# A gated attention and feed-forward block on one core: loads reordered, batch 1's scaling moved, logits in column groups

## The chip, the cores and the metric

The kernel runs on one core of a Trainium2 chip. The metric is the device time of one execution in microseconds (us). The kernel before was run three times: 215.27, 215.66 and 215.71 us, median 215.66. PE in the rows is TensorE, ACT ScalarE, DVE VectorE, POOL GpSimd and SP SyncE.

## The reference

Four batches of 512 positions with 512 features. First a product with a context, both operands rounded to an FP8 grid with one scale for the whole tensor; then a feed-forward part with eight low-rank experts that a softmax weighs.

```python
def quant(x):                      # one amax over all four batches
    scale = 448.0 / max(abs(x).max(), 1e-12)
    return fp8_e4m3(clip(x * scale)) / scale
# x, ctx: (4, 512, 512); U: (8, 512, 64); V: (8, 64, 512)
x = x + tanh(g_xattn) * (quant(layernorm(x)) @ quant(ctx) + mask)
y = layernorm(x)
h = relu(y @ W1 + b1)
alpha = softmax(h @ W2 + b2)       # (4, 512, 8)
vy = einsum('krd,bsd->bskr', V, y)
x = x + tanh(g_ffn) * einsum('bsk,kdr,bskr->bsd', alpha, U, vy)
```

## The kernel before

Each engine has its own program, in which the order of the work is written out by hand; semaphores join them. T = C = E = 4 tiles of 128, K = 8 experts, R = 64, B = 4 batches.

*Head.* SyncE's queue issues the loads in this order: x of batches 0 and 1 (in halves), ctx 0, x 2, W1, x 3, V, ctx 1, ctx 2, U in four pieces (packets of 256 bytes), ctx 3, and then b2, b1 and W2. VectorE takes moments and, once ScalarE has normalised, maxima of x (x_max, L633) and of ctx (ctx_max, L637). The four maxima of ctx are joined in all_max(1), spread over the partitions by a TensorE transpose (spread, L969), and scales(1) makes the quantisation scale of ctx. Nothing can be quantised ahead of it. Meanwhile the weights are split into a high and a low f16 part: TensorE turns a block (turn_weight, L979), ScalarE takes the high part (hi_chunk, L450), TensorE computes the rest (rest_of_weight, L986 and L987), ScalarE takes the low part (lo_chunk, L454). sum_abs (L441) gives the scale of each weight. keep_warm (L966) are filler products.

*Quantising.* For each half of a batch's x and ctx ScalarE writes two passes (scale_half): magic, the absolute value times a constant (L460), and the scaled value in place (L462). VectorE then does shift (L687) and to_grid (L699), 128x1024 each, which gives xq and cq in f16.

*Batch 0* goes through with finer steps than the others: add_attn (L708) adds the product to x, attn_moments and pair_norms give the norm for a pair of tiles, ScalarE's norm_pair (L473) writes y, TensorE turns it, hi_pair (L479) takes the high part, VectorE's lo_y_turned (L745) the low part. hidden_first and hidden_part (TensorE) make h, relu_half (L484) writes it to hT.

*Every batch* then has: logits (logit_products, L1075), 16 f32 products with eight columns each, that are slipped between f16 products; softmax_down and softmax_up on VectorE with exp_low (L494) on ScalarE between; v_products (three f16 passes, L956, L958 and L960); weigh (L786), hi_z on ScalarE (L500), lo_z on VectorE (L794), a DMA transpose of z (turn_z, L305); o_products (the same L956 to L960) and add_ffn (L807), then the store. In the loop over batches 1 to 3 TensorE runs hidden(b), attend(b+1) with the logits of b between, v_products(b), o_products(b). Beside z the engines prepare y of batch b+1: norm_x1 on ScalarE, lo_y on VectorE, turn_y in SyncE's queue.

## Time and profile before

| | |
|---|---|
| median of 3 runs | 215.66 us |
| profiled execution | 215.46 us, span 213.7 us |
| TensorE busy | 181.8 us (85%) |
| VectorE busy | 145.8 us (68%) |
| ScalarE busy | 111.5 us (52%) |
| GpSimd busy | 49.9 us (23%) |
| chain that ended last | PE 53%, DVE 17%, SP's queue 14%, DMA 8%, ACT 4% |
| VectorE waited for logits (L1075) | 16.6 us, three times |
| ScalarE waited for weigh (L786) | 20.0 us, 14 times |

The page cuts the span in 40 slices of 5.3 us; a digit is the busy share in tenths. TensorE is at 9 from the twelfth slice on with few exceptions; VectorE is at 9 in the head and between 80 and 105 us. DMA is full in the first six slices. The chain of waits names, in order of time, what released each step; where it changes the engine, the timeline of that engine shows how long it had waited.

### The profile page before, as it was taken

Reading aid. Unit: us, or ns where it says so; the run is one execution under the profiler, and the core shown is the slowest. Engines: PE = TensorE matmul, PEld = TensorE weight load, DVE = VectorE, ACT = ScalarE, POOL = GpSimd, SP = SyncE. Lnnn points to the kernel's source line nnn. Section 1 sums busy time; section 2 is a strip of 40 time slices with the busy share of each in tenths; the row PEclk is TensorE's granted clock in tenths of the full one; section 3 lists DMA queues with packets and bytes.
Section 4 is the critical chain, followed back from the end, with each engine's and each line's share of the span. In section 5 each row is a group of like instructions: output and inputs, shape, how many; then the busy total and the mean of one; then the engine's idle time right before and its main releaser. Section 6 shows DMA issues by size and latency. Waiting matters only on the chain.

```text
span 213.7 us, 2983 instructions
## 1 busy us (share of the span) xinstructions
PE 181.8 (85%) x1107; PEld 112.5 (53%) x1107; DVE 145.8 (68%) x268; ACT 111.5 (52%) x152; POOL 49.9 (23%) x92
## 2 busy tenths in 40 slices
PE   0480437499999989888999999899999999999994
PEld 0220436387976766333888544344764444484443
DVE  0799997799949699979967665895676561005623
ACT  2089978699897742459648947212114731212200
POOL 3178969541000000050035230004513000000000
PEclk9999996889999999999999999999999999999999
DMA  3899999000050220458940047982004884000752
GB/s 98 341 387 387 386 300 269 1 3 2 0 52 0 52 49 11 87 77 168 222 126 3 0 94 151 140 211 93 0 3 78 166 181 165 3 0 0 140 156 101
DMA packets 50417, 25.14 MB, mean 118 GB/s; under 512 B 43105, under 2 KB 43361, under 8 KB 50401
## 3 DMA queue, kind: packets, MB, share of 16 engines
q1 hardware_dynamic: 50112, 24.93, 46.6%
q8 instruction: 9, 0.15, 0.3%
q14 instruction: 6, 0.05, 0.1%
q10 hardware_dynamic: 290, 0.01, 0.1%
HBM read 11.57 MB, written 4.19 MB: 74 GB/s over the span
## 4 chain that ended last, share of the span: by engine, by line
PE 53%; DVE 17%; SPq 14%; DMA 8%; ACT 4%; issue 2%; DVEq 0%
PE prod L956 14%; PE prod L958 14%; PE prod L960 14%; SPq L273 6%; PE side L997 5%; DMA zT<-z 4%; DMA cx<-in_ctx 3%; PE side L1075 3%; SPq L246 2%; DVE cq L699 2%; DVE cx L687 2%; SPq L242 2%; PE prod L986 2%; DVE bn L713 2%; DVE cx L786 2%
## 5 line engine op out<-in xcount | busy, mean ns | idle before, releaser
L387 POOL TENSOR_TENSOR x<-x,tmask 128x512 f32<-128x512 f32 x16 | 19.9, 1268 | 38.6 <-DVE cq L699 38.5
L960 PE MATMUL prod<-yT,W_lo 128*128 128x256 f16 (+1 forms) x88 | 27.4, 312 | 0.0
L958 PE MATMUL prod<-yT,W_hi 128*128 128x256 f16 (+1 forms) x88 | 27.4, 312 | 0.0
L956 PE MATMUL prod<-yT,W_hi 128*128 128x256 f16 (+1 forms) x88 | 27.4, 312 | 0.0
L956 PE MATMUL prod<-UT_hi,zT 128*128 128x512 f16 (+1 forms) x64 | 23.9, 373 | 2.6 <-DMA zT<-z 2.6
L958 PE MATMUL prod<-UT_lo,zT 128*128 128x512 f16 (+1 forms) x64 | 23.9, 373 | 0.0
L960 PE MATMUL prod<-UT_hi,zT 128*128 128x512 f16 (+1 forms) x64 | 23.9, 373 | 0.0
L956 PE MATMUL prod<-VT_hi,yT 128*128 128x512 f16 x56 | 21.2, 379 | 0.7 <-DVE x L708 0.7
L960 PE MATMUL prod<-VT_hi,yT 128*128 128x512 f16 x56 | 21.2, 379 | 0.0
L958 PE MATMUL prod<-VT_lo,yT 128*128 128x512 f16 x56 | 21.2, 379 | 0.0
L1075 PEld LDWEIGHTS side<-W,hT 128*128 128x128 f32 x128 | 19.7, 189 | 2.3 <-ACT hT L489 0.6
L500 ACT ACTIVATE z<-cx 128x512 f16<-128x512 f32 x16 | 10.0, 628 | 20.0 <-DVE cx L786 20.0
L489 ACT ACTIVATE hT<-prod,b,wdown 128x512 f32<-128x512 f32 x8 | 6.2, 779 | 25.8 <-PE prod L960 25.8
L794 DVE TENSOR_TENSOR z<-cx,z 128x512 f16<-128x512 f32 x16 | 11.1, 692 | 10.5 <-ACT z L500 10.5
L1075 PE MATMUL side<-W,hT 128*128 128x8 f32 x128 | 17.5, 223 | 0.0
L997 PE MATMUL side<-cq,xqT 128*128 128x512 f16 x52 | 15.7, 378 | 0.2 <-DVE cq L699 0.2
L365 POOL TENSOR_SCALAR ve<-mv 128x4 f32<-128x4 f32 x7 | 1.4, 193 | 60.8 <-DVE mv L718 53.2
L708 DVE SCALAR_TENSOR_TENSOR x<-side,undo_a,x 128x512 f32<-128x512 f32 x13 | 9.6, 744 | 8.3 <-PE side L997 8.2
L807 DVE SCALAR_TENSOR_TENSOR x<-prod,undo_o,x 128x512 f32<-128x512 f32 x15 | 11.0, 747 | 5.8 <-PE prod L960 5.8
L625 DVE BATCH_NORM_STATS2 bn<-x 128x6 f32<-128x512 f32 x16 | 10.1, 681 | 7.0 <-DMA x<-in_x 6.8
L1098 PE MATMUL prod<-magic,ones 1*128 1x512 f32 x8 | 7.2, 1073 | 8.3 <-DMA magic<-in_mask_Bx1xS_ff 8.3
L484 ACT ACTIVATE hT<-prod,b,wdown 128x256 f32<-128x256 f32 x16 | 9.0, 568 | 9.8 <-PE prod L960 8.2
(150 smaller groups left out, 389.0 us busy)
## 6 DMA issues: line engine op xcount, KB each, us to landing
out<-x SPq DMA_DIRECT2D x15, 256.0 KB, 2.4
x<-in_x SPq DMA_DIRECT2D x6, 512.0 KB, 8.1
cx<-in_ctx SPq DMA_DIRECT2D x3, 1024.0 KB, 14.2
cx<-in_ctx SPq DMA_DIRECT2D x2, 512.0 KB, 9.5
hT<-in_L_ffn_W SPq DMA_DIRECT2D x1, 1024.0 KB, 13.3
x<-in_x SPq DMA_DIRECT2D x1, 1024.0 KB, 15.3
yT<-in_L_ffn_V SPq DMA_DIRECT2D x1, 1024.0 KB, 14.1
zT<-in_L_ffn_U SPq DMA_DIRECT2D x4, 256.0 KB, 9.5
```

The costliest lines, as they stand in the source:

```text
L273: sp.dma_start(U_raw4[:, c], U_in[:, c * P:(c + 1) * P, :].rearrange("k p r -> p k r"))\
L387: g.tensor_tensor(xt, xt, tmask[:, b, :], ALU.add).then_inc(mask_added, 1)
L500: nc.scalar.activation(hi_of(z16, t), z_tile(b, t), ACT.Copy).then_inc(z_hi_ready, 1)
L625: link(v.bn_stats(bn[:, b, t, :], x[:, b * T + t, :]))
L708: v.scalar_tensor_tensor(xt, attend_bank(b, t)[:, :], undo_a[:, :], xt, ALU.mult, ALU.add)\
L794: v.tensor_tensor(lo_of(z16, t), z_tile(b, t), hi_of(z16, t), ALU.subtract).then_inc(z_lo_ready, 1)
L807: v.scalar_tensor_tensor(xt, F[t][:, :], undo_o[:, :], xt, ALU.mult, ALU.add)\
L956: mm(dst, a_hi(c), m_hi(c), start=(c == 0), stop=False)
L958: mm(dst, a_hi(c), m_lo(c), start=False, stop=False)
L960: last = mm(dst, a_lo(c), m_hi(c), start=False, stop=(c == 3))
L997: last = mm(attend_bank(b, t)[:, :], xqT[:, t, c, :], cq[:, c, :], start=(c == 0), stop=(c == C - 1))
L1075: last = mm(logit_bank(b, t), hT[:, c, t * P:(t + 1) * P], W2[:, c, :], start=(c == 0), stop=(c == C - 1))
```

## The change

Five things are changed.

1. ctx 3 is issued ahead of U. U's sum of absolutes is taken in two halves, as its pieces land; ScalarE takes all four high parts of V before them, and TensorE does V's rests 1 to 3 before it spreads the maximum of ctx.
2. The two gates are loaded as single numbers; a TensorE product spreads them over the partitions.
3. x of batch 1: GpSimd writes the scaled value, ScalarE only magic (magic_x1). GpSimd also takes the low parts of z(0,0) and z(0,1).
4. The logits of batches 1 to 3: W2 is padded with zeros to 32 columns. Chunk c of W2 is the stationary operand, hT the moving one with 512 columns, and the result goes to partitions 32c to 32c+31 of one bank. ScalarE copies the bank (take_lparts), and four f32 products with a 0/1 matrix (pick) add the four parts and turn them.
5. ScalarE's passes are ordered anew around batch 1, and in the loop z stands ahead of the norm and y of the next batch on ScalarE, VectorE and in SyncE's queue.

```diff
@@ sync
             load_ctx(1)
             load_ctx(2)
+            load_ctx(3)
             for c in range(C):
                 sp.dma_start(U_raw4[:, c], U_in[:, c * P:(c + 1) * P, :].rearrange("k p r -> p k r"))\
-                  .then_inc(w_loaded[2], 16)
-            load_ctx(3)
+                  .then_inc(u_begun if c < 2 else w_loaded[2], 16)
...
             for b in range(1, B):
-                turn_z(b, 0)
-                for t in range(1, T):
+                for t in range(T - 1):
                     turn_z(b, t)
-                    if b + 1 < B:
-                        turn_y(b + 1, t - 1)
                 if b + 1 < B:
-                    turn_y(b + 1, T - 1)
+                    turn_y(b + 1, 0)
+                turn_z(b, T - 1)
+                if b + 1 < B:
+                    for t in range(1, T):
+                        turn_y(b + 1, t)
@@ gpsimd
+            for h in range(2):
+                half = xn[:, 1, h * HW:(h + 1) * HW]
+                g.tensor_scalar(half, half, qscale[:, 0:1], 1.0, ALU.mult, ALU.mult).then_inc(x1_scaled, 1)
...
+            for t in range(2):
+                pool.wait_ge(z_ready, t + 1)
+                pool.wait_ge(z_hi_ready, t + 1)
+                g.tensor_tensor(lo_of(z16, t), z_tile(0, t), hi_of(z16, t), ALU.subtract).then_inc(z0_lo_ready, 1)
@@ scalar
+            def magic_x1(h):
+                act.wait_ge(xq_ready, h + 1)
+                act.wait_ge(x1_scaled, h + 1)
+                nc.scalar.activation(magic[:, 0, h * HW:(h + 1) * HW], xn[:, 1, h * HW:(h + 1) * HW], ACT.Abs,
+                                     scale=KEEP4).then_inc(x_scaled, 1)
...
+            def take_lparts(b):
+                act.wait_ge(lparts_ready, b)
+                nc.scalar.activation(lparts[:, :], G[3][:, :], ACT.Copy).then_inc(lparts_out, 1)
@@ vector
                 softmax_up(b)
-                if ahead:
-                    gather_moments(b + 1, range(T)).then_inc(moments1_ready, 1)
-                weigh(b, 0)
-                lo_z(b, 0)
-                for t in range(1, T):
+                for t in range(T):
                     weigh(b, t)
                     lo_z(b, t)
-                    if ahead:
-                        lo_y(b + 1, t - 1)
+                    if ahead and t >= 2:
+                        lo_y(b + 1, t - 2)
@@ tensor
+            def logit_groups(b):
+                for _ in range(4):
+                    yield
+                pe.wait_ge(relu_ready, chunks_before(b + 1))
+                for c in range(C):
+                    last = mm(G[3][c * Q:(c + 1) * Q, :], W2[:, c, :], hT[:, c, :], start=True, stop=True)
+                last.then_inc(lparts_ready, 1)
+                for _ in range(4):
+                    yield
+                pe.wait_ge(lparts_out, b)
+                for t in range(T):
+                    last = mm(logit_bank(b, t), lparts[:, t * P:(t + 1) * P], pick[:, :], start=True, stop=True)
+                    if t == T - 1:
+                        last.then_inc(logits_ready, 1)
+                    yield
...
-            rest_of_weight(1, V_block, 1, VT_hi, vt_hi_ready, vt_rest)
-            pe.wait_ge(w_summed, 3)
-            spread(G[2][:, 2 * P:3 * P], wsum[:, 2:3]).then_inc(wtop_spread, 1)
+            for c in range(1, C):
+                rest_of_weight(1, V_block, c, VT_hi, vt_hi_ready, vt_rest)
             pe.wait_ge(amax_ready[1], 1)
             spread(G[1][:, 0:P], amax2[:, 1:2]).then_inc(amax_spread[1], 1)
-            for c in (2, 3):
-                rest_of_weight(1, V_block, c, VT_hi, vt_hi_ready, vt_rest)
+            pe.wait_ge(w_summed, C)
+            for h in range(2):
+                spread(G[2][:, (2 + h) * P:(3 + h) * P], wsum[:, 2 + h:3 + h]).then_inc(wtop_spread, 1)
```

The order of ScalarE around batch 1's quantising, before (relu_half is L484, magic L460, scaled values L462, norm_pair L473, hi_pair L479):

```order
L484 ACTIVATE hT<-prod,b,wdown 128x256 x2
L460 ACTIVATE magic<-xn,qscale 128x1024
L462 ACTIVATE xn<-xn,qscale 128x1024
L484 ACTIVATE hT<-prod,b,wdown 128x256 x2
L460 ACTIVATE magic<-cx,qscale 128x1024
L462 ACTIVATE cx<-cx,qscale 128x1024
L473 ACTIVATE cx<-x,nmr,rstd 128x512 x2
L460 ACTIVATE magic<-cx,qscale 128x1024
L462 ACTIVATE cx<-cx,qscale 128x1024
L479 ACTIVATE yT<-prod 128x4x128 x2
```

and in the changed kernel (relu_half is L530, magic of x L508, magic of ctx L492, scaled values L497, norm_pair L519, hi_pair L525):

```order
L530 ACTIVATE hT<-prod,b,wdown 128x256 x2
L508 ACTIVATE magic<-xn 128x1024
L530 ACTIVATE hT<-prod,b,wdown 128x256
L492 ACTIVATE magic<-cx,qscale 128x1024
L530 ACTIVATE hT<-prod,b,wdown 128x256
L497 ACTIVATE cx<-cx,qscale 128x1024
L492 ACTIVATE magic<-cx,qscale 128x1024
L519 ACTIVATE cx<-x,nmr,rstd 128x512 x2
L525 ACTIVATE yT<-prod 128x4x128 x2
L497 ACTIVATE cx<-cx,qscale 128x1024
```

The scaled values of x (xn) are gone from ScalarE, and the last scaled ctx moved from ahead of hi_pair to behind it.

VectorE between the norm of batch 0's second pair and the first softmax, before (shift L687, to_grid L699, lo_y_turned L745):

```order
L735 SCALAR_TENSOR_TENSOR nmr<-mv,rstd 128x2
L699 SCALAR_TENSOR_TENSOR xq<-magic,xn 128x1024
L687 SCALAR_TENSOR_TENSOR xn<-magic,xn 128x1024
L745 TENSOR_TENSOR yT<-prod,yT 128x4x128 x2
L699 SCALAR_TENSOR_TENSOR xq<-magic,xn 128x1024
L687 SCALAR_TENSOR_TENSOR cx<-magic,cx 128x1024
L699 SCALAR_TENSOR_TENSOR cq<-magic,cx 128x1024
L687 SCALAR_TENSOR_TENSOR cx<-magic,cx 128x1024
L699 SCALAR_TENSOR_TENSOR cq<-magic,cx 128x1024
L766 TENSOR_TENSOR logit<-side,b 128x16
```

and in the changed kernel (shift L748, to_grid L760, lo_y_turned L806):

```order
L796 SCALAR_TENSOR_TENSOR nmr<-mv,rstd 128x2
L748 SCALAR_TENSOR_TENSOR xn<-magic,xn 128x1024
L760 SCALAR_TENSOR_TENSOR xq<-magic,xn 128x1024
L748 SCALAR_TENSOR_TENSOR cx<-magic,cx 128x1024
L806 TENSOR_TENSOR yT<-prod,yT 128x4x128 x2
L760 SCALAR_TENSOR_TENSOR cq<-magic,cx 128x1024
L748 SCALAR_TENSOR_TENSOR cx<-magic,cx 128x1024
L760 SCALAR_TENSOR_TENSOR cq<-magic,cx 128x1024
L827 TENSOR_TENSOR logit<-side,b 128x16
```

To_grid of x's first half stands before the norm now; behind it two halves of x became one, and one shift of ctx stands ahead of lo_y_turned.

TensorE at attend(2) with the logits of batch 1, before (attend L997, logits L1075):

```order
L997 MATMUL side<-cq,xqT 128x512 x5
L1075 MATMUL side<-W,hT 128x8
L997 MATMUL side<-cq,xqT 128x512
L1075 MATMUL side<-W,hT 128x8
L997 MATMUL side<-cq,xqT 128x512
L1075 MATMUL side<-W,hT 128x8
L997 MATMUL side<-cq,xqT 128x512
L1075 MATMUL side<-W,hT 128x8
L997 MATMUL side<-cq,xqT 128x512
L1075 MATMUL side<-W,hT 128x8
L997 MATMUL side<-cq,xqT 128x512
L1075 MATMUL side<-W,hT 128x8
```

and in the changed kernel (attend L1056, the four column groups L1148, the products with pick L1154):

```order
L1056 MATMUL side<-cq,xqT 128x512 x5
L1148 MATMUL side<-hT,W 32x512 x4
L1056 MATMUL side<-cq,xqT 128x512 x4
L1154 MATMUL side<-pick,lparts 128x8
L1056 MATMUL side<-cq,xqT 128x512
L1154 MATMUL side<-pick,lparts 128x8
L1056 MATMUL side<-cq,xqT 128x512
L1154 MATMUL side<-pick,lparts 128x8
L1056 MATMUL side<-cq,xqT 128x512
```

The 16 small products between f16 products became four of 512 columns in a row and four small ones.

## Rows read from the trace of the kernel before

**Rows 1.** Chain of waits: start us, us, what.

```profile
15.50 2.58 SPq L246
...
30.64 7.43 DMA cx<-in_ctx
...
92.11 4.76 DMA zT<-z
```

**Rows 2.** L246 from 15 to 17 us, its DMAs' landing; ScalarE's timeline.

```profile
DMA to landing us min/median/max: 14.2/14.3/14.4
...
34.63 1.91 ACT L441 ACTIVATE UT_hi<-zT 128x2048 bf16<-128x2048 f32 x1 [0.88 <-DMA zT<-in_L_ffn_U]
```

**Rows 3.** VectorE's timeline: start us, us, engine, line, operation, [idle before <- releaser].

```profile
36.17 0.15 DVE L660 TENSOR_SCALAR qscale<-qrec 128x1 f32<-128x1 f32 x1
38.10 2.29 DVE L637 TENSOR_REDUCE amax<-cx 128x1 f32<-128x2048 f32 x1 [1.78 <-DMA cx<-in_ctx]
...
43.09 1.22 DVE L699 SCALAR_TENSOR_TENSOR xq<-magic,xn 128x1024 f16<-128x1024 bf16 x1
```

**Rows 4.** TensorE's timeline, from 35 to 55 us.

```profile
35.15 1.91 PE L986 MATMUL prod<-z,yT 128*128 128x128 f32 x8
...
40.63 0.32 PE L969 MATMUL side<-ident,amax 128*128 128x128 f32 x1 [2.99 <-DVE amax L647]
...
53.10 1.05 PE L986 MATMUL prod<-z,zT 128*128 128x128 f32 x8
...
54.21 1.05 PE L986 MATMUL prod<-z,zT 128*128 128x128 f32 x8
```

**Rows 5.** Stretches of 1 us: busy by engine, then PEclk, granted clock.

```profile
37.00:38.00 1.00, 0.65 (x3) 0.08 (x1) 0.00 (x0) 1.00 (x2) 1.00 (x1) 0.77 0.20 23
...
41.00:42.00 1.00, 1.00 (x6) 1.00 (x6) 0.90 (x6) 0.05 (x1) 0.00 (x0) 0.50 0.00 0
```

**Rows 6.** VectorE's timeline, from 61 to 85 us.

```profile
61.22 1.23 DVE L687 SCALAR_TENSOR_TENSOR xn<-magic,xn 128x1024 f32<-128x1024 bf16 x1 [2.24 <-ACT xn L462]
...
72.70 1.29 DVE L745 TENSOR_TENSOR yT<-prod,yT 128x512 f16<-128x512 f32 x2 [1.86 <-ACT yT L479]
...
78.76 1.23 DVE L699 SCALAR_TENSOR_TENSOR cq<-magic,cx 128x1024 f16<-128x1024 bf16 x1
...
84.50 0.68 DVE L794 TENSOR_TENSOR z<-cx,z 128x512 f16<-128x512 f32 x1
```

**Rows 7.** ScalarE's timeline, from 72 to 81 us.

```profile
72.09 1.05 ACT L479 ACTIVATE yT<-prod 128x512 f16<-128x512 f32 x2
...
80.52 0.21 ACT L494 ACTIVATE ex<-low 128x16 f32<-128x16 f32 x1 [1.32 <-DVE low L770]
```

**Rows 8.** GpSimd's timeline at 33 us.

```profile
33.44 1.97 POOL L401 TENSOR_SCALAR hT<-hT,wup 128x2048 f32<-128x2048 f32 x1
```

**Rows 9.** TensorE's timeline: turns of y, the two gaps ahead of o_products.

```profile
70.47 1.03 PE L951 MATMUL prod<-ident,cx 128*128 128x128 f32 x8
...
96.92 0.39 PE L956 MATMUL prod<-UT_hi,zT 128*128 128x512 f16 x1 [1.82 <-DMA zT<-z]
...
137.30 0.39 PE L956 MATMUL prod<-UT_hi,zT 128*128 128x512 f16 x1 [0.77 <-DMA zT<-z]
```

**Rows 10.** TensorE's timeline at the logits of batches 1 and 3.

```profile
112.59 1.24 PE L997 MATMUL side<-cq,xqT 128*128 128x512 f16 x5
...
114.16 0.38 PE L997 MATMUL side<-cq,xqT 128*128 128x512 f16 x1
...
114.51 0.38 PE L997 MATMUL side<-cq,xqT 128*128 128x512 f16 x1
...
188.63 0.38 PE L960 MATMUL prod<-VT_hi,yT 128*128 128x512 f16 x1
...
189.20 0.38 PE L956 MATMUL prod<-VT_hi,yT 128*128 128x512 f16 x1
```

**Rows 11.** The page's costliest groups: line, engine, operation, xcount | busy, mean ns.

```profile
L1075 PE MATMUL side<-W,hT 128*128 128x8 f32 x128 | 17.5, 223 | 0.0
```

More of the change, by code:

```diff
@@ L362, in _ @@
                                 pattern=[[-1, P]], channel_multiplier=1).then_inc(consts_ready, 1)
+            for c in range(C):
+                g.affine_select(out=pick[:, :], in_=pick[:, :], compare_op=ALU.not_equal, fill=1.0, base=-Q * c,
+                                pattern=[[-1, K]], channel_multiplier=1).then_inc(pick_ready, 1)
+                pool.wait_ge(pick_ready, c + 1)
             def inverse_std(slot):
@@ L582, in _ @@
                 ahead, further = b + 1 < B, b + 2 < B
-                for e in range(C):
-                    if b == 1:
-                        relu_half(1, 0, e)
-                    else:
-                        relu_h(b, e)
                 if b == 1:
                     for e in range(C):
-                        relu_half(1, 1, e)
+                        relu_half(1, 0, e)
+                    relu_half(1, 1, 0)
+                    magic_of(3, 0, 0)
+                    relu_half(1, 1, 1)
+                    relu_half(1, 1, 2)
+                    scaled_of(3, 0, 0)
+                    relu_half(1, 1, 3)
+                else:
+                    for e in range(C):
+                        relu_h(b, e)
                 if further:
-                    scale_half(b + 2, 0, 0)
-                    scale_half(b + 2, 0, 1)
+                    magic_of(b + 2, 0, 1)
+                take_lparts(b)
+                if further:
+                    scaled_of(b + 2, 0, 1)
                     scale_half(b + 2, 1, 0)
                 exp_low(b)
+                hi_z(b, 0)
+                hi_z(b, 1)
+                if ahead:
+                    norm_x1(b + 1, 0)
+                hi_z(b, 2)
+                if ahead:
+                    norm_x1(b + 1, 1)
+                hi_z(b, 3)
+                if ahead:
+                    norm_x1(b + 1, 2)
+                    norm_x1(b + 1, 3)
                 if further:
                     scale_half(b + 2, 1, 1)
-                hi_z(b, 0)
-                for t in range(1, T):
-                    hi_z(b, t)
-                    if ahead:
-                        norm_x1(b + 1, t - 1)
-                if ahead:
-                    norm_x1(b + 1, T - 1)
         @block.vector
@@ L661, in scales, with weight_scales @@
                  .then_inc(qscale_ready[which], 1)
[L663 removed]
+            def weight_scales(n, count):
                 here = slice(n, n + count)
[L665 to L667 removed]
+                dve.wait_ge(wtop_spread, 2 * n if n else 2)
+                sums = G[2][:, n * P:(n + 2) * P].rearrange("p (n q) -> p n q", n=count)
+                link(v.tensor_reduce(wtop[:, here], sums, AX.X, ALU.max))
                 join()
@@ L845, in _ @@
             shift(1, 0, 0)
+            to_grid(1, 0, 0)
             add_attn(0, 2)
@@ L851, in _ @@
             pair_norms(1)
-            to_grid(1, 0, 0)
             shift(1, 0, 1)
+            to_grid(1, 0, 1)
+            shift(1, 1, 0)
             lo_y_turned(2)
             lo_y_turned(3)
-            to_grid(1, 0, 1)
-            for h in range(2):
-                shift(1, 1, h)
-                to_grid(1, 1, h)
+            to_grid(1, 1, 0)
+            shift(1, 1, 1)
+            to_grid(1, 1, 1)
             softmax_down(0, 0, (0, 1))
@@ L864, in _ @@
             add_attn(1, 0)
-            lo_z(0, 0)
             add_attn(1, 1)
-            lo_z(0, 1)
             add_attn(1, 2)
```

105 lines of the change are left out of this document (65 added, 40 removed).

## The prediction
> **What bounds the kernel now.** I read the page's busy slices first, then the chain of waits in order of time, then the timeline of each engine where the chain changes engine. Three stretches come out. Until 42 us the chain is the loading of inputs: SyncE's queue issues U's four pieces before ctx of batch 3, ctx 3 lands 7.43 us after its issue at 30.64, and only then can VectorE take its maximum [rows 1]. From 42 to 97 us the chain goes back and forth between VectorE, ScalarE and TensorE; VectorE is nearly full there. From 97 us on TensorE is busy without a gap, but for 0.77 us at 137.30 [rows 9], so from there only work removed from TensorE, that gap, or the tail can shorten anything.
>
> **Head: ctx 3 ahead of U.** ctx 2 was issued at 15.50 [rows 1] and landed 14.4 us later, at 29.9 [rows 2]. ctx 3 now takes the queue place right behind it, at 18.1. ctx 1 and 2, the same bytes, were issued 2.6 us apart and landed 2.8 apart (14.2 and 14.4), so ctx 3 lands near 32.7 and U near 34.6 + 2.8 = 37.4. VectorE was free at 36.17 + 0.15 and idled 1.78 us for ctx 3 [rows 3]. At most these 1.78 us go; what is late next is VectorE itself. I don't take them all. The maximum must be spread by a TensorE transpose, and TensorE now has V's rests 1 to 3 in front of it, where before it had only rest 1. A rest has 8 f32 records, 1.91 us at half clock and 1.05 at full; with its f16 product behind, the next starts 1.11 after it at full clock (53.10 to 54.21) [rows 4]. Rest 1 starts at 35.15 and is over 1.91 and an f16 product later, near 37.3; at 37 to 38 us the granted clock is on its way back (0.77, from 0.50) [rows 5], so rests 2 and 3 take 1.11 each: 39.5. The maximum would be ready at 36.35 + 2.3 + 0.2 = 38.9. So the spread moves from 40.63 [rows 4] to 39.5: **-1.1**. Bounds: -1.8 if TensorE is prompt; +0.9 if rests 2 and 3 run at half clock (37.3 + 2 x 2.1 = 41.5). ScalarE's two sums over U's halves (1.91 for the whole before) [rows 2] lie before 39.9 and hold nobody up.
>
> Gates as one descriptor each, spread by TensorE, with mask products and tmask behind: nothing, since nobody on the path waits for tmask. The two new fills and four selects run on GpSimd ahead of batch 0's moments, which VectorE can only compute once x has landed. Without that cover they would cost under 1 us together, as an estimate: the largest has under a tenth of the elements of a half of x, which takes 1.0 [rows 8].
>
> **Middle: batch 1 scaled elsewhere, two low parts on GpSimd.** Here VectorE is the queue to count.
> (a) shift(1,0,0) waited 2.24 us for ScalarE's scaled x [rows 6]. GpSimd now scales x of batch 1. A 128x2048 multiply takes it 1.97 us, so a half costs 1.0 [rows 8]; both are done before 55 us, and ScalarE needs only the magic half. The shift comes at 59 and its to_grid in the old hole (61 to 63 us).
> (b) lo_y_turned(2) waited 1.86 us [rows 6] for ScalarE, which was in scale_half(1,1,1) until it began the high parts at 72.09 [rows 7]. Now hi_pair(1) stands ahead of that scaling. TensorE turns y from 70.47 to 71.5 [rows 9], so the high parts (1.05 for two) are ready at 71.5 and 72.0. shift(1,1,0) fills VectorE until 72.0, the low parts are over at 73.3 where they ended at 73.9. hidden_first(1) gains 0.5.
> (c) After that VectorE has three pieces of 1.2 us for ctx 1 left instead of five for xq and ctx: it ends at 76.8 where cq was ready at 79.99 [rows 6]. What is late next is the exponent: it stands behind four relus, the last of which was over at 79.20 (80.52 less 1.32) [rows 7] and moves by TensorE's 0.5. So exp at 78.8 instead of 80.52, weigh(0,0) 1.7 us earlier.
> (d) lo_z(0,0) and lo_z(0,1) leave VectorE, 2 x 0.6 us (0.68 long in its row, the starts overlap) [rows 6]. GpSimd does them at about 1.0 us each (a quarter of a 128x2048 pass is 0.5, a subtraction of two inputs costs more), so each z(0,0) and z(0,1) is some 0.4 us later than VectorE would have had it. Both v products of 2.6 us still stand ahead of their use, so this is covered; without the cover it is 0.4.
> (a) to (d) give at lo_z(0,2) 1.7 + 1.2 = 2.9, against which TensorE (no wait for cq nor for add_attn(1,3)) is free for o_products(0,2) at 92.9. The transpose of z(0,2), 4.76 us from 92.11 on the chain [rows 1] to TensorE's start at 96.92 after 1.82 idle [rows 9], remains the last to arrive. The middle gives **-3.0**. Bounds: -4.0 if the transpose lands in under 3.6 us, for then TensorE's 92.9 is the limit; -1.7 if only the exponent's move comes through.
>
> **Logits of batches 1 to 3.** Before: 16 f32 products of 8 columns for a batch, one or two after each f16 product. A step of f16 plus one is 0.35 us (114.16 to 114.51) and an f16 product alone 0.215 (1.24 for five, less the last one's 0.38, over four) [rows 10], so 0.14 each, 2.2 us a batch. In batch 3 a step with two is 0.57 (188.63 to 189.20): 0.355 for two, 2.84 us [rows 10]. Now: four f32 products of 512 columns, each in its own 32 columns of the array, and four of 8 columns that pick and add, 4 x 0.14 = 0.56. No row shows a product on a part of the array. An f32 product leaves two records (128 for 64) [rows 11], and a record of 128 columns takes 0.11 us at full clock (1.11 less 0.215 for the f16 product, over 8) [rows 4], so 0.44 for 512 columns.
> - End to end: 8 x 0.44 = 3.5.
> - All four groups side by side: 2 x 0.44 = 0.9.
> - What I take: the two records of one product use the same columns, so the second waits for the first, while the next group's first can run beside it. In program order that is a staircase of 5 record times, 2.2.
> I add 0.2 for going into and out of the narrow form (between 0 and 0.8, the 0.38 of one f16 record at each end). So 2.2 + 0.56 + 0.2 = 2.96: +0.75 in batch 1, +0.75 in batch 2, +0.12 in batch 3, **+1.6** in all. ScalarE's copy of the parts (1.05 for two 128x512 passes, so 0.5 to 0.7) [rows 7] has four f16 products of 0.215 to hide behind; up to 0.2 us may show, inside that 0.2.
>
> The Trainium skill, "TensorEngine Tiling (Array Packing)", section Tiling Modes, says that tiles run in parallel, but that a change of tiling mode drains the engine; no run here shows either yet. "TensorE: Matmul & The Clock Gate" of the Trainium skill, Part 3, says that matmuls start and end in program order, which speaks for the staircase and against all four at once; with the parallel rule alone the logits would come to the second price.
>
> **z first in batches 1 and 2.** Before, norm and y stood between the z of batch 1 in all queues, and TensorE waited 0.77 us for z(1,3) [rows 9]. Now two low parts of y on VectorE (2 x 0.6) [rows 6] and four passes on ScalarE (4 x 0.5) [rows 7] no longer stand ahead of z(1,3): it comes 1.2 to 3.2 us earlier, against the 0.8 needed. The last y, for hidden(2), loses at most the one transpose issue that stands ahead of it and gains the earlier start. Neither is the last: **-0.8**; bounds 0 and -0.8. Batch 2 had no gap, so nothing.
>
> **Sum.** -1.1 - 3.0 - 0.8 + 1.6 = -3.3 us. The profiled execution took 215.46 (span 213.7 and 1.8 around it): 212.2. The median of the runs is 0.2 above it, 215.66: **212.4**.
>
> **Rivals.**
> - *Groups really side by side* (0.9): 1.66 us a batch, -0.54 twice and -1.2 in batch 3, so -2.3 instead of +1.6: 215.66 - 4.9 - 2.3 = 208.5. For it: the four weights go to different columns; against it: the two records in order. Chance 0.22.
> - *Groups end to end* (3.5), the slower side: 4.28 a batch, +2.1 twice and +1.4, together +5.6 against -4.9 elsewhere: 216.4. It decides from a group time of 3.2 us on, where the logits eat the 4.9. For it: every f32 record in this trace follows its forerunner, none overlaps by more than the latency. Chance 0.28.
> - *The head is lost*, with the staircase: TensorE is idle from about 40.3, when the last of three spreads is over, until xq is ready at 43.2 (43.09 + 1.22, less 1.1) [rows 3]. Before, after 2.99 us of idleness ahead of 40.63 [rows 4], the granted clock was 0.50 at 41 to 42 us [rows 5], half of the full 2.4 GHz. If 2.9 us do the same later, the 40 filler products stretch past the arrival of cq and the 1.1 is gone: 213.5. Chance 0.12.
> - The forecast, 0.38; its own range 211 to 214.
>
> Below 215.2 and above 216.1 count as changed, about what can be told here (0.2%). Faster: 0.36 of the forecast's 0.38, 0.22, 0.06 of the end-to-end case, 0.08 of the lost head: 0.72. Slower: 0.17 of the end-to-end case and 0.03 of the rest: 0.20. Same: 0.08. The range runs from 207.4 (side by side with 1 us more in the middle) to 217.4 (end to end with the head lost).
>
> **What would show it.** Four 32-wide f32 products in each of batches 1 to 3: whether the first's start to the last's end is 0.9, 2.2 or 3.5 us. The ctx 3 maximum starting without idle at 36.3 and the second qscale near 40.7. Granted clock 1.00 from 42 to 45 us. VectorE without its waits of 2.24 and 1.86, o_products(0,2) starting near 92.9 in the old frame less 1.1, no TensorE gap in batch 1's o_products. It is wrong if TensorE waits for ScalarE's copy of the parts, if y of batch 2 or 3 lands after hidden could start, or if GpSimd's low parts hold z(0,0).

## The result, and the profile after

The changed kernel takes **206.81 us** (median of 4 runs, 206.51 to 207.62) against 215.57 (215.27 to 215.71) for the kernel before on the same chip: ratio 0.9605, 95% interval 0.9578 to 0.9632. The forecast was 212.4, with a range of 207.4 to 217.4. The sign was right; the gain is 8.8 us where 3.3 were forecast, and the time lies below the range. The profiled execution took 206.51 us, with a span of 204.7 (before 213.7).

The page of the changed kernel: engines, then the granted clock by slices, the input queue of ScalarE, and the chain.

```profile
PE 177.7 (87%) x1062; PEld 104.5 (51%) x1062; DVE 144.3 (71%) x266; ACT 111.4 (54%) x155; POOL 57.3 (28%) x102
...
PEclk9999997999999999999999999999999999999999
...
q10 hardware_dynamic: 6, 0.01, 0.0%
...
PE 67%; DVE 16%; DMA 7%; ACT 3%; issue 2%; SPq 2%; POOL 1%; DVEq 0%; POOLq 0%
```

To see where the 9.0 us of span came from, I read the start of the same TensorE instructions in both traces and took the differences:

| milestone (start on TensorE) | before | after | gained up to here | gained in this stretch |
|---|---|---|---|---|
| last four products of batch 0's first attention | 49.16 | 46.74 | 2.42 | 2.42 |
| first attention product of batch 2 | 112.59 | 106.86 | 5.73 | 3.31 |
| first attention product of batch 3 | 150.34 | 143.05 | 7.29 | 1.56 |
| first V product of batch 3 | 187.13 | 179.46 | 7.67 | 0.38 |
| first o_products of batch 3 | 200.43 | 191.49 | 8.94 | 1.27 |
| end | 213.7 | 204.7 | 9.0 | 0.06 |

**Logits.** TensorE's timeline of the changed kernel at the logits of batch 1 (start us, us, line, operation, count), beside [rows 10]:

```profile
106.86 1.24 PE L1056 MATMUL side<-cq,xqT 128*128 128x512 f16 x5
108.03 1.06 PE L1148 MATMUL side<-hT,W 128*32 128x512 f32 x8
109.03 1.04 PE L1056 MATMUL side<-cq,xqT 128*128 128x512 f16 x4
109.90 0.30 PE L1154 MATMUL side<-pick,lparts 128*128 128x8 f32 x2
110.06 0.38 PE L1056 MATMUL side<-cq,xqT 128*128 128x512 f16 x1
```

The four products in column groups are eight records (a record is one entry of the profile; an f32 product leaves two), and the next f16 product starts 1.00 us after the first of them (108.03 to 109.03). The forecast had 2.2 for the staircase, 0.9 was the price of the rival "side by side". Going into the narrow form costs 0.10 us: the first of the eight records starts 1.17 us after the first of the five f16 products, which by themselves take 5 x 0.215 = 1.07. With the 0.12 by which 1.00 exceeds 2 x 0.44 on the way out, that is the 0.2 that the forecast allowed for both. The records of L1148 by themselves, first in a window that ends at 108.2 us, then in one that ends at 109.5 (duration in ns min/median/max, first and last start):

```profile
L1148 PE MATMUL side<-hT,W x4: 617/617/617, 108.0 to 108.0; 128*32 128x512 f32 x4
...
L1148 PE MATMUL side<-hT,W x8: 592/604/617, 108.0 to 108.5; 128*32 128x512 f32 x8
```

Four records start together at 108.0 and the other four half a microsecond later. That these four belong to four different groups follows from e4 below, where the records of one group start one after the other. So the second record of each product waits for its own group only, and no group waits for another's second record.

Three times in the program the weight load of the first product with pick waited for ScalarE's copy of the parts, 0.7 us together. In batch 1:

```profile
109.81 0.30 PEld L1154 LDWEIGHTS side<-pick,lparts 128*128 128x128 f32 x2 [0.24 <-ACT lparts L540]
```

The product itself starts at 109.90, 0.87 us after the four f16 products ahead of it began, and these take 4 x 0.215 = 0.86. So the load waits beside them, and the copy costs TensorE nothing that can be seen.

**Start of the loads.** VectorE's timeline of the kernel before, first us: its wait for the first and the second half of x.

```profile
5.68 1.28 DVE L625 BATCH_NORM_STATS2 bn<-x 128x6 f32<-128x512 f32 x2 [5.68 <-DMA x<-in_x]
8.11 1.29 DVE L625 BATCH_NORM_STATS2 bn<-x 128x6 f32<-128x512 f32 x2 [1.14 <-DMA x<-in_x]
```

The same in the changed kernel:

```profile
4.10 1.29 DVE L685 BATCH_NORM_STATS2 bn<-x 128x6 f32<-128x512 f32 x2 [4.10 <-DMA x<-in_x]
5.66 1.29 DVE L685 BATCH_NORM_STATS2 bn<-x 128x6 f32<-128x512 f32 x2 [0.28 <-DMA x<-in_x]
```

All inputs come earlier by about as much. What the transfers did in that time, before, in windows of half a us (stretch, length, busy share and count of PE, PEld, DVE, ACT, POOL, then PEclk, share of the DMA engines, GB/s):

```profile
2.50:3.00 0.50, 0.00 (x0) 0.00 (x0) 0.00 (x0) 0.50 (x1) 0.00 (x0) 1.00 0.35 53
3.00:3.50 0.50, 0.00 (x0) 0.00 (x0) 0.00 (x0) 0.50 (x1) 0.00 (x0) 1.00 0.45 53
3.50:4.00 0.50, 0.00 (x0) 0.00 (x0) 0.00 (x0) 0.01 (x1) 0.00 (x0) 1.00 0.72 246
```

and in the changed kernel:

```profile
2.50:3.00 0.50, 0.00 (x0) 0.00 (x0) 0.00 (x0) 0.50 (x1) 0.36 (x3) 1.00 1.03 397
3.00:3.50 0.50, 0.00 (x0) 0.00 (x0) 0.00 (x0) 0.11 (x1) 0.24 (x2) 1.00 1.05 410
3.50:4.00 0.50, 0.00 (x0) 0.00 (x0) 0.00 (x0) 0.00 (x0) 0.19 (x1) 1.00 1.09 418
```

Before, the loads moved 53 GB/s until 3.5 us, with x already issued at 0.7; now they move 397 there. A second trough follows: 41 and 0 GB/s from 5.0 to 6.0 us before, 266 and 303 in the changed kernel. What is gone is 284 packets in ScalarE's queue, q10 on the page, which has 6 left. Before:

```profile
q10 hardware_dynamic: 290, 0.01, 0.1%
```

**Head.** TensorE's timeline of the changed kernel, beside [rows 4]:

```profile
37.16 1.05 PE L1045 MATMUL prod<-z,yT 128*128 128x128 f32 x8
38.05 0.38 PE L1046 MATMUL prod<-VT_hi,minus 128*128 128x512 f16 x1
38.27 0.27 PE L1028 MATMUL side<-ident,amax 128*128 128x128 f32 x1
...
42.41 2.40 PE L1025 MATMUL side<-ident 128*128 128x128 f16 x40
...
46.74 1.04 PE L1056 MATMUL side<-cq,xqT 128*128 128x512 f16 x4 [0.51 <-DVE cq L760]
```

VectorE's of the changed kernel, beside [rows 3]:

```profile
34.86 2.28 DVE L697 TENSOR_REDUCE amax<-cx 128x1 f32<-128x2048 f32 x1
37.17 0.16 DVE L707 TENSOR_REDUCE amax<-amax 128x1 f32<-128x5 f32 x1
38.58 0.29 DVE L713 TENSOR_REDUCE aall<-side 128x1 f32<-128x128 f32 x1 [1.25 <-PE side L1028]
```

VectorE no longer waits for ctx 3. It waits 1.25 us for the spread, which stands behind V's rests, as forecast.

The profiled execution is the fastest of the four. Its mean granted clock is 0.992, that of the other three 0.983. Over 205 us this makes some 3.3 us at half clock (1.2 GHz) in it, which is the stretch of the rests from 33 to 37 us, and some 7 us in each of the others; no trace shows where the others had them, but the filler products at half clock of e1, e3, e5, e6 and e7 below would account for it.

**Middle.** VectorE's timeline of the changed kernel, beside [rows 6]:

```profile
56.48 1.21 DVE L748 SCALAR_TENSOR_TENSOR xn<-magic,xn 128x1024 f32<-128x1024 bf16 x1
...
69.66 1.28 DVE L806 TENSOR_TENSOR yT<-prod,yT 128x512 f16<-128x512 f32 x2
...
76.38 0.17 DVE L837 TENSOR_REDUCE tot<-ex 128x2 f32<-128x16 f32 x1 [1.42 <-ACT ex L544]
```

ScalarE's, beside [rows 7]:

```profile
76.14 0.21 ACT L544 ACTIVATE ex<-low 128x16 f32<-128x16 f32 x1
```

GpSimd's, beside [rows 8]:

```profile
48.22 2.22 POOL L434 TENSOR_SCALAR xn<-xn,qscale 128x1024 f32<-128x1024 f32 x2
...
78.49 2.28 POOL L442 TENSOR_TENSOR z<-cx,z 128x512 f16<-128x512 f32 x2 [23.03 <-ACT z L550]
```

and TensorE's at o_products(0,2), beside [rows 9]:

```profile
91.19 0.39 PE L1015 MATMUL prod<-UT_hi,zT 128*128 128x512 f16 x1 [0.64 <-DMA zT<-z]
```

The waits of 2.24 and 1.86 us are gone, the exponent comes 4.4 us earlier than before (80.52) and is now what VectorE waits for, and o_products(0,2) starts 5.73 us earlier with a gap of 0.64. It is TensorE's only listed idle time after 60 us; the 0.77 in batch 1 is gone.

### The profile page after: what moved, and what is told of

Its sections match the earlier page's. It is cut to its first block, busy times and chain, and to the rows that moved or that the text cites. A ratio compares the mean times of both kernels' runs of the same rounds, so it can differ in the third digit from the quotient of the medians.

```text
span 204.7 us, 2912 instructions
## 1 busy us (share of the span) xinstructions
PE 177.7 (87%) x1062; PEld 104.5 (51%) x1062; DVE 144.3 (71%) x266; ACT 111.4 (54%) x155; POOL 57.3 (28%) x102
## 4 chain that ended last, share of the span: by engine, by line
PE 67%; DVE 16%; DMA 7%; ACT 3%; issue 2%; SPq 2%; POOL 1%; DVEq 0%; POOLq 0%
PE prod L1015 17%; PE prod L1019 17%; PE prod L1017 17%; DMA x<-in_x 5%; PE side L1056 4%; PE prod L1045 2%; DMA zT<-z 2%; DVE amax L693 2%; DVE bn L774 2%; DVE bn L685 2%; DVE x L769 2%; PE side L1148 1%; ACT xn L459 1%; DVE cq L760 1%; DVE xq L760 1%
## 5 line engine op out<-in xcount | busy, mean ns | idle before, releaser
L855 DVE TENSOR_TENSOR z<-cx,z 128x512 f16<-128x512 f32 x14 | 9.7, 693 | 10.8 <-ACT z L550 10.8
L1056 PE MATMUL side<-cq,xqT 128*128 128x512 f16 x52 | 14.1, 379 | 0.5 <-DVE cq L760 0.5
L685 DVE BATCH_NORM_STATS2 bn<-x 128x6 f32<-128x512 f32 x16 | 10.2, 684 | 5.6 <-DMA x<-in_x 5.4
L530 ACT ACTIVATE hT<-prod,b,wdown 128x256 f32<-128x256 f32 x16 | 9.0, 563 | 8.8 <-PE prod L1019 7.8
L1038 PE MATMUL prod<-ident,yT 128*128 128x128 f32 x16 | 3.4, 406 | 11.3 <-DMA yT<-in_L_ffn_V 11.3
L459 ACT ACTIVATE xn<-x,nmr,rstd 128x512 f32<-128x512 f32 x16 | 11.7, 802 | 2.5 <-POOL rstd L392 2.5
L1015 PEld LDWEIGHTS prod<-yT,W_hi 128*128 128x128 f16 x88 | 8.6, 98 | 5.0 <-issue 0.5
L774 DVE BATCH_NORM_STATS2 bn<-x 128x6 f32<-128x512 f32 x16 | 10.7, 687 | 0.2
```

The costliest lines, as they stand in the source:

```text
L459: last = nc.scalar.activation(xn[:, b, t * D:(t + 1) * D], x[:, b * T + t, :], ACT.Identity, bias=nmr[:, b, t:t + 1], scale=rstd[:, b, t:t ...
L685: link(v.bn_stats(bn[:, b, t, :], x[:, b * T + t, :]))
L774: link(v.bn_stats(bn[:, B + b, t, :], x[:, b * T + t, :]))
L855: v.tensor_tensor(lo_of(z16, t), z_tile(b, t), hi_of(z16, t), ALU.subtract).then_inc(z_lo_ready, 1)
L1015: mm(dst, a_hi(c), m_hi(c), start=(c == 0), stop=False)
L1056: last = mm(attend_bank(b, t)[:, :], xqT[:, t, c, :], cq[:, c, :], start=(c == 0), stop=(c == C - 1))
```

## The experiments

Each is a version of the changed kernel, but for e2, which starts from the kernel before. Ratios are to the kernel before (medians 215.24 and 215.41), and "x us over the changed kernel" is the difference of ratios to its 0.9605, by 215.4 us. The two intervals together leave such a difference uncertain by 0.7 us (e4, e9, e10, e11, e12) to 1.3 us (e1, e3), by about 1.1 for e5 to e8; what is smaller is not told apart.

**e1: the gates' old loads back in the changed kernel.**

```
-            act.dma_start(gates[:, 0:1], g_xattn.unsqueeze(0))
+            act.dma_start(gates[:, 0:1], g_xattn.unsqueeze(0).to_broadcast([P, 1]))
     (g_ffn likewise; tanh reads gates, the spreading product is gone)
```

> The changed kernel with the gates loaded as before, each number to 128 partitions, and the tanh taken straight from them. Theory 1 (the 256 tiny packets stand in the way of the first loads of x): the first moments start at 5.7 us as before, not at 4.1, and the whole is 1.3 us slower than the changed kernel, about 208.1. Rival (the head's first 1.3 us has nothing to do with the gates, as my prediction had it): first moments at 4.1, 206.8.

209.09 us (4 runs, 208.69 to 209.61), ratio 0.9698 [0.9644, 0.9753]: 2.0 over the changed kernel. VectorE's timeline of e1 starts as that of before does:

```profile
5.63 1.29 DVE L685 BATCH_NORM_STATS2 bn<-x 128x6 f32<-128x512 f32 x2 [5.63 <-DMA x<-in_x]
8.14 1.28 DVE L685 BATCH_NORM_STATS2 bn<-x 128x6 f32<-128x512 f32 x2 [1.22 <-DMA x<-in_x]
```

The start of the work on x goes back by 1.53 us. The rest of the 2.0 is within the uncertainty, and within what the clock in the head does from run to run: the 40 filler products took 3.78 us in this profile, 2.40 in that of the changed kernel.

**e2: the new gates alone, in the kernel before.** The edit is e1's the other way round.

> The kernel before with only the new gates (two single numbers, spread by a TensorE product). Theory 1: all loads land 1.3 us earlier, ctx 3 too, so 215.6 - 1.3 = 214.3. Rival 1 (prediction): 215.6. Rival 2 (the gain is there but ctx 3, the last to land, is not earlier since U's small packets set the pace): first moments at 4.1 but 215.6 in all.

213.78 us (10 runs, 212.66 to 214.81), ratio 0.993 [0.9903, 0.9957]: 1.5 less than before (0.9 to 2.1). First work on x at 4.04 us. "Nothing", the prediction's price for this part, is refuted from both sides.

**e11: the changed kernel, with two such loads into a tile that nobody reads, ahead of its own.**

```
+            act.dma_start(spare[:, 0:1], g_xattn.unsqueeze(0).to_broadcast([P, 1]))
+            act.dma_start(spare[:, 1:2], g_ffn.unsqueeze(0).to_broadcast([P, 1]))
```

> The changed kernel, its gates as they are now, with two more loads ahead of them that spread the numbers to 128 partitions of a tile that nobody reads. Theory (256 packets of 4 bytes hold the first loads up, however the gates are used): first moments at 5.6 instead of 4.1 us and 1.5 us or more slower than the changed kernel, 208.3. Rival (what cost time was the route of the gates): 206.8.

209.46 us (5 runs, 208.96 to 210.37), ratio 0.9737 [0.9711, 0.9762]: 2.8 over the changed kernel. First work on x at 5.67 us. The gates' use (tanh, tmask, the spreading product) is as in the changed kernel; only the two loads of 128 packets of 4 bytes are more. So it is these loads that hold up the first of x, not anything that waits for the gates: work on x starts before the gates are in, which come later here (the product that spreads them waits until 8.4 us instead of 4.3). Whether that delay adds to the 2.8 is not shown, nor does any run tell the number of the packets from their size. The windows of e11, with columns as above, show the same trough (and 41 and 0 GB/s from 5.0 to 6.0 us, as before):

```profile
2.50:3.00 0.50, 0.00 (x0) 0.00 (x0) 0.00 (x0) 0.19 (x1) 0.36 (x3) 1.00 0.43 58
3.00:3.50 0.50, 0.00 (x0) 0.00 (x0) 0.00 (x0) 0.50 (x1) 0.25 (x2) 1.00 0.41 58
```

**e3: the 16 small logit products back.**

```
-                    small = logit_groups(b)
+                    small = logit_products(b, 4, 1)
     (in the last batch logit_products(b, 4, 2); ScalarE's take_lparts is gone)
```

> The changed kernel with the 16 small products of 8 columns for the logits of batches 1 to 3, without ScalarE's copy. Theory 1 (four groups side by side): a batch's logits cost 1.0 + 0.56 us now against 2.2, 2.2 and 2.84, so this kernel is 0.65 + 0.65 + 1.25 = 2.5 us slower, 209.3. Staircase of my prediction (2.2 + 0.56 + 0.2): it would be 1.6 us faster, 205.2.

210.13 us (4 runs, 209.81 to 211.69), ratio 0.9765 [0.971, 0.982]: 3.4 over the changed kernel. In its trace the step from V's first product to o_products takes 10.90 us in batches 1 and 2 and 13.30 in batch 3, as before; in the changed kernel 10.36, 10.36 and 12.03. That is 0.54 + 0.54 + 1.27 = 2.35 us for the groups. The remaining 1.0 is within the uncertainty of 1.3. The profile can't settle it: it shows the slowest of the four runs (211.69), with a head 2.25 us later than that of the changed kernel (last four products at 48.99 against 46.74, V's rest 0 in 2.05 us and the fillers in 3.78, both at half clock), though nothing was changed there, and with a wait of 0.33 for y of batch 2 at 135.93 that the changed kernel doesn't have.

**e4: the four products in one column group, accumulated.**

```
-                    last = mm(G[3][c * Q:(c + 1) * Q, :], W2[:, c, :], hT[:, c, :], start=True, stop=True)
+                    last = mm(G[3][0:Q, :], W2[:, c, :], hT[:, c, :], start=(c == 0), stop=(c == C - 1))
```

> The changed kernel with all four 512-column products in partitions 0 to 31, summed there, so that the other 96 partitions keep what was in the bank and the logits of batches 1 to 3 are not the reference's. Theory 1 (the overlap comes from the different column groups): eight records of 0.44 follow each other, 3.5 instead of 1.0 us three times, 206.8 + 7.5 = 214.3. Rival (a 32-column f32 product is simply quick, 0.25 us each, wherever it lies): 206.8.

215.14 us (10 runs, 214.19 to 216.1), ratio 0.998 [0.9954, 1.0005]: 8.1 over the changed kernel, which is all of its gain but 0.4 us that can't be told from nothing.

**e12: in two column groups**, products 0 and 2 in one, 1 and 3 in the other.

```
+                    last = mm(G[3][c % 2 * Q:(c % 2 + 1) * Q, :], W2[:, c, :], hT[:, c, :], start=(c < 2), stop=(c >= 2))
```

> The changed kernel with the logits in two column groups, chunks 0 and 2 summed in partitions 0 to 31, 1 and 3 in 32 to 63; the other 64 partitions keep what was there, so the logits of batches 1 to 3 are not the reference's. Theory (records in one group follow each other at 0.44 us, those of different groups start together): 4 x 0.44 = 1.8 us for a batch against 1.06 and 3.62, so 3 x 0.8 = 2.4 us slower than the changed kernel, 209.2. Rival (only all four groups overlap): 214 as with one group.

209.9 us (4 runs, 209.31 to 210.08), ratio 0.9745 [0.9729, 0.9762]: 3.0 over the changed kernel. TensorE's timeline at batch 1's logits, of e4 and, behind it, of e12:

```profile
109.28 3.62 PE L1148 MATMUL side<-hT,W 128*32 128x512 f32 x8
112.83 1.04 PE L1056 MATMUL side<-cq,xqT 128*128 128x512 f16 x4
```

```profile
109.15 1.91 PE L1148 MATMUL side<-hT,W 128*32 128x512 f32 x8
110.99 1.04 PE L1056 MATMUL side<-cq,xqT 128*128 128x512 f16 x4
```

The same eight records: 3.55 us to the next product in one group, 1.84 in two, 1.00 in four. That is 8, 4 and 2 record times of 0.44 (3.52, 1.76, 0.88), plus 0.03, 0.08 and 0.12. The eight records of e4 start between 109.3 and 112.3 us, 0.43 apart; with 0.43 the remainder is about the same in all three, 0.11, 0.12 and 0.14, and is what coming out of the narrow form costs. The three traces have the same 1.17 us from the first f16 product ahead of the group to its first record, so going in costs 0.10 in each. A staircase would give 5 record times for four groups and 5 for two as well (second record of one beside the first of the next). So in these three arrangements the time goes by the records in the fullest group. Two things stay untested: products of one group next to each other in the program with another group behind them, and whether a group is held together by its columns of the array or by its partitions of the bank, for in every run the two go together.

**e6: ctx 3 behind U again.**

```
-            load_ctx(3)          (ahead of U's four pieces)
+            load_ctx(3)          (behind them)
```

> The changed kernel with ctx 3 issued behind U as before. Theory: ctx 3 lands near 38.07 - 1.3 = 36.8, its maximum is ready at 39.2 where now the spread stands at 38.3 behind the rests, so 0.9 us slower than the changed kernel, 207.7. Prediction's bound: the whole idle of 1.8. Rival (gates gave all of the head's gain): 206.8.

208.12 us (6 runs, 207.37 to 209.68), ratio 0.9658 [0.9613, 0.9703]: 1.1 over the changed kernel. In its trace TensorE, done with the rests, waits for the maximum:

```profile
39.90 0.32 PE L1028 MATMUL side<-ident,amax 128*128 128x128 f32 x1 [1.18 <-DVE amax L707]
```

The spread comes at 39.90 instead of 38.27, and TensorE waits where it did not. That is what ctx 3 does for the head; the 1.1 in time is no larger than its uncertainty.

**e5: the maximum's spread ahead of V's last rest.**

```
-            for c in range(1, C):
+            for c in range(1, C - 1):
                 rest_of_weight(1, V_block, c, VT_hi, vt_hi_ready, vt_rest)
             pe.wait_ge(amax_ready[1], 1)
             spread(G[1][:, 0:P], amax2[:, 1:2]).then_inc(amax_spread[1], 1)
+            rest_of_weight(1, V_block, C - 1, VT_hi, vt_hi_ready, vt_rest)
```

> The changed kernel with the spread of ctx's maximum ahead of V's rest 3 instead of behind it. Theory (the head of the changed kernel is bound by TensorE's rests, VectorE waited 1.25 us for the spread): up to 1.1 us faster than the changed kernel, 205.7. Rival (the time comes back at the next wait, the fillers or cq): 206.8.

206.0 us (6 runs, 205.32 to 207.33), ratio 0.9557 [0.9509, 0.9604]: 1.0 less than the changed kernel, the intervals overlapping. The spread comes at 37.41, 0.86 earlier, but the last product of the head's attention at 46.89, no earlier than the 46.74 of the changed kernel. Two rows of TensorE's timeline in e5 say why:

```profile
41.15 0.95 PE L1010 MATMUL side<-ident,xq 128*128 128x128 f16 x8 [2.07 <-DVE xq L760]
41.89 3.74 PE L1025 MATMUL side<-ident 128*128 128x128 f16 x40
```

The fillers ran for 3.74 us instead of 2.40, with a granted clock of 0.50 from 42 to 44 us and 0.65 at 44 to 45, and stood in front of cq, which VectorE had ready. This is the rival "the head is lost", in small.

**e9: e5, with fillers placed by need**: 50 instead of 16 ahead of V's rests, 36 new ones in the hole ahead of the turn of xq, 30 instead of 40 behind it.

```
-            keep_warm(G[3], 16)
+            keep_warm(G[3], 50)
...
+            keep_warm(G[3], 36)
-            keep_warm(G[0], 40)
+            keep_warm(G[0], 30)
```

> The changed kernel with the early spread, and with filler products where TensorE idled in the head: 50 instead of 16 ahead of V's rests, 36 new ones ahead of the turn of xq, 30 instead of 40 behind it. Theory (the head of the changed kernel is set by TensorE's clock: rests at half clock hold the spread up, fillers at half clock hold attend up): granted clock 1.00 from 32 to 48 us, spread at 37.35 without a wait of VectorE over 0.4, last attend of the head near 45.8 instead of 46.7 to 47.8 in the profiles so far, about 1.2 us faster than the changed kernel, 205.4. Rival (the fillers themselves are in the way, or the next wait takes it): 206 or more.

205.91 us (5 runs, 204.99 to 206.12), ratio 0.9552 [0.9531, 0.9572]: 1.1 less than the changed kernel, the interval clear of its own; against e5 no difference that can be told. The granted clock is 1.00 in every us from 28 to 48, and the rests take 1.05 to 1.13 us each. The head's last product comes at 46.63, no earlier, since the inputs happened to come about 0.7 us later in this profile.

**e10: e9, with batch 0's first exponent ahead of the fourth relu.**

```
-            for e in range(C):
+            for e in range(C - 1):
                 relu_half(0, 1, e)
             exp_low(0, 0, slice(0, 2))
+            relu_half(0, 1, C - 1)
```

> The kernel of e9 with batch 0's first exponent ahead of the fourth relu of the second half. Theory: VectorE's wait of 1.4 us for the exponent goes; what is late next is TensorE at o_products(0,2), which waited 0.64 us: 0.6 us faster than e9, 204.8. Rival (the chain there doesn't go through the exponent): as e9.

**205.03 us** (4 runs, 204.8 to 205.25), ratio 0.9524 [0.9511, 0.9537]: 1.7 less than the changed kernel, 10.2 less than before, the fastest of all versions (its interval just overlaps that of e9). The page of e10 gives the granted clock by slices:

```profile
PEclk9999999999999999999999999999999999999999
```

TensorE's timeline of e10 in the head has the early spread and short fillers:

```profile
37.37 0.32 PE L1029 MATMUL side<-ident,amax 128*128 128x128 f32 x1 [1.70 <-DVE amax L708]
...
41.56 1.84 PE L1026 MATMUL side<-ident 128*128 128x128 f16 x30
```

And VectorE's shows what is left of the wait for the exponent, which was 1.42:

```profile
74.41 0.17 DVE L838 TENSOR_REDUCE tot<-ex 128x2 f32<-128x16 f32 x1 [0.28 <-ACT ex L544]
```

TensorE has no listed gap after 60 us. In e9 it had one, but not at o_products(0,2): it waited in the hidden layer of batch 1 for the last piece of batch 0's result on VectorE:

```profile
100.08 0.28 PE L1015 MATMUL prod<-yT,W_hi 128*128 128x256 f16 x1 [0.51 <-DVE x L868]
```

So what the exponent's earlier start gave shows as this gap, by way of VectorE's list, and not as the 0.64 us in front of o_products(0,2) that its expectation names. From the head's last four attention products to batch 2's first it takes 60.01 us in e9 and 59.59 in e10; the other 0.74 between the two profiles is their heads (46.63 and 45.89), by the inputs that came late in e9.

**e7: ScalarE scales x of batch 1 and VectorE takes the two low parts again.**

```
-                g.tensor_scalar(half, half, qscale[:, 0:1], 1.0, ALU.mult, ALU.mult).then_inc(x1_scaled, 1)
-                g.tensor_tensor(lo_of(z16, t), z_tile(0, t), hi_of(z16, t), ALU.subtract)
-            magic_x1(0)
+            scale_half(1, 0, 0)      (magic_x1(1) likewise)
+            lo_z(0, 0)               (behind add_attn(1, 0); lo_z(0, 1) behind add_attn(1, 1))
```

> The changed kernel with x of batch 1 scaled by ScalarE and the low parts of z(0,0) and z(0,1) on VectorE again, ScalarE's new order kept. Theory (VectorE sets the middle): the two low parts put 1.2 us back, less nothing since TensorE waits for z(0,2) already, and ScalarE's two passes some more: 1.2 to 2.2 us slower than the changed kernel, about 208.5. Rival (the reordering alone gave the middle's 3.3 us): 206.8.

209.39 us (6 runs, 208.87 to 210.71), ratio 0.9718 [0.9677, 0.976]: 2.4 over the changed kernel. From the head's last attention product to batch 2's first it takes 61.63 us (47.68 to 109.31), the changed kernel 60.12, the kernel before 63.43: GpSimd's help is worth 1.5 of the middle's 3.3; the other 1.8 is the difference, and is put down to the new order of ScalarE and VectorE without a run of its own. TensorE's wait for z(0,2) is back:

```profile
93.64 0.39 PE L1007 MATMUL prod<-UT_hi,zT 128*128 128x512 f16 x1 [1.74 <-DMA zT<-z]
```

The other 0.9 lies in this profile's head: the spread at 38.25 is that of the changed kernel, but the fillers took 3.87 us. Whether that is chance or comes from ScalarE's longer list there, this run doesn't settle.

**e8: z and y of the loop in the old order.** The three queues (SyncE's turns, ScalarE's high parts and norms, VectorE's low parts) in batches 1 and 2 as before.

```
-                for t in range(T - 1):
-                    turn_z(b, t)
+                turn_z(b, 0)
+                for t in range(1, T):
+                    turn_z(b, t)
+                    if b + 1 < B:
+                        turn_y(b + 1, t - 1)
     (likewise hi_z with norm_x1, and lo_z with lo_y)
```

> The changed kernel with norm and y of the next batch between the z of batches 1 and 2, as before, on all three queues. Theory (they put z(1,3) behind TensorE): the gap of 0.8 us ahead of batch 1's last o_products comes back and, TensorE being 0.6 us earlier there, up to 1.4: 207.6 to 208.2. Rival (the earlier logits carry it): 206.8.

207.51 us (6 runs, 207.17 to 208.9), ratio 0.9627 [0.9588, 0.9665]: 0.5 over the changed kernel, which the intervals don't tell from nothing. Its trace has 10.70 us from o_products(1,0) to the next hidden layer (124.41 to 135.11), the changed kernel 10.36 (122.33 to 132.69), the kernel before 11.40: of the 1.04 us gained there the order gives 0.34. The rest came with what else had changed before it, which this run doesn't take apart.

## Why the prediction was wrong, step by step

| step | forecast | measured | by |
|---|---|---|---|
| gates | 0 | -1.5 | e2; put back they cost 2.0 (e1) and 2.8 (e11), clock included |
| ctx 3 ahead, rest of the head | -1.1 | -1.0 | 2.42 in the trace less 1.34 to 1.5; e6 -1.1 |
| middle | -3.0 | -3.3 | trace; e7: 1.5 of it GpSimd's |
| z first, batch 1 | -0.8 | -1.0, of it 0.34 the order | trace; e8 |
| logits, batches 1 to 3 | +1.6 | -2.35 | trace; e3, e4, e12 |
| y of batch 3 | 0 | +0.2 | trace (169.10: 10.57 us after o_products of batch 2 began, 10.36 before) |

**The step that failed is the group's time in the logits part**, "in program order that is a staircase of 5 record times, 2.2". It makes 3.95 of the 5.7 us between forecast and result. The rival "groups really side by side" had the mechanism and the size: 0.54 twice and 1.2, with a measured 0.54, 0.54 and 1.27. It was given 0.22 because I took "the second record of a product waits for the first" to hold up the next group's first as well as its own second. The first half of that is right (2 record times, not 1), the second isn't: four records start at 108.0, four at 108.5, and the logits of a batch take 1.00 us plus 0.10 to go in where the forecast had 2.2 plus 0.2. The end-to-end rival had 0.28, and the reason for it, that no f32 record of the kernel before overlaps its forerunner, was no evidence: all of those use the whole array. e4 shows what it would have cost had it been true, 215.14 us.

The Trainium skill, "TensorEngine Tiling (Array Packing)", section Tiling Modes, says that different tiles can run weight loads and products in parallel; e4, e12 and the changed kernel agree, with 3.55, 1.84 and 1.00 us. The same section of the Trainium skill says that a change of mode drains the engine; going in costs 0.10 us here and coming out 0.11 to 0.14. "TensorE: Matmul & The Clock Gate" of the Trainium skill, Part 3, says that matmuls start in program order, and gives a speedup of 2.38 for three column tiles of 512. I drew the staircase from the order and passed over the speedup. The order may well hold for whole products, which a view in tenths of a us doesn't show; it does not hold record by record, for four groups have a record each started by 108.0 and their second ones only at 108.5. And four groups are 3.55 times as fast as one.

**The second failure is "nothing" for the gates.** I looked only at who waits for tmask, and nobody on the path does. The cost was not in a wait for the gates but in what their packets do to the transfers beside them: both loads are issued by ScalarE in the same microsecond as x by SyncE, and the first half of x landed 4.9 us after its issue where it now takes 3.4. The rows to read were there: 290 packets in the queue q10 for 0.01 MB, beside 53 GB/s over 1 us with x in flight, and 41 and 0 GB/s in the us from 5.0. It shifts everything, since the head follows the loads.

**What held.** Of the head: the maximum starts without idle, the limit is the spread behind V's rests; forecast 39.5 without the gates, measured 38.27 with their 1.3 to 1.5. Within it one term was too small: the forecast had rests 2 and 3 at full clock, but rest 2 began with a granted clock of 0.50 and took 1.53 us instead of 1.05; from rest 1's start to the spread it was 4.83 us where 4.35 were forecast. Of the middle: both waits gone, shift(1,0,0) now at 56.48, no wait for cq, the exponent last on VectorE's side (1.42), the transpose of z(0,2) last for TensorE. The forecast's sum puts o_products(0,2) at 96.92 - 4.1 = 92.8; less the gates' 1.4 that is 91.4, and 91.19 was measured. (Its list of signs has 92.9 less 1.1 = 91.8 for the same start, which is not its sum but its bound, with TensorE last; the gap of 0.64 in front of it says that the transpose was last, as in the sum.) ScalarE's copy of the parts, one of its signs of being wrong, does not hold TensorE up. Another came true in small: y of batch 3 landed after the hidden layer could start, by 0.2 us. The last of its transposes is issued at 165.7 and takes 3.2 to 3.3 us, so it lands near 169.0, and the layer starts at 169.10. The order of z and y is not the reason, since e8 has 10.58 us there as well. The -0.8 for batch 1's gap came out (no gap there), but by e8 the order gives only 0.34 of the 1.04 measured; that the rest came with the other changes is luck, for the forecast didn't count on it.

(One figure of the rivals is off by a little: with the forecast's own terms the end-to-end case eats the 4.9 from a group time of 3.3 us on, not 3.2.)

Had the logits been priced at the side-by-side rival's figure and the gates at e2's, the sum would be 212.4 - 3.9 - 1.5 = 207.0, against 206.81.

## What to carry to other kernels

Packing small f32 products into the column groups of the array is worth its price when the groups are evenly filled: count the records in the fullest group, and add 0.2 us for going in and out. At the start of a kernel look at small packets, not only at bytes: a broadcast of one number over 128 partitions can hold up the large loads beside it, and a product with a row of ones spreads the number instead. When a rival's whole evidence against is that no row shows the case, it needs a chance near that of the forecast, and a range that reaches its time with the other terms' errors added.

## What the runs showed of the hardware

- Products of 32 columns in different groups run side by side although each is two f32 records: 8 records in 1.06 us over four groups, 1.91 over two, 3.62 in one; the records of one group follow each other at 0.43 to 0.44. Going into the narrow form between f16 products costs 0.10 us, coming out 0.11 to 0.14.
- Two loads of one number to 128 partitions each (256 packets of 4 bytes) hold the first loads at 53 to 58 GB/s for a microsecond (before, e11), where 397 GB/s and more flow without them, and at 41 and 0 GB/s for another from 5.0 us on, where it is 266 and 303.
- The granted clock in the head differs from run to run of nearly the same code. V's rest 0 took 1.13 us in the changed kernel, and 2.05 in e5, both after TensorE had been idle for 3.4 to 4.2 us; 40 filler products took 2.40 us or up to 3.87. In e3, which changes nothing in the head, its end comes 2.25 us later than in the changed kernel, 0.45 of it by the start of rest 0 and the rest with the clock, so differences of that size between single profiles prove nothing. With more fillers in the holes (e9, e10) the clock stayed at 1.00, that is 2.4 GHz, in both profiles, and the mean clock of all nine runs is 0.992 or more, where three of the changed kernel's four have 0.983. The runs don't come closer together by it: e10's four lie within 0.45 us, but e9's five within 1.1, as the changed kernel's do.
